# An AdaLN transformer block on eight cores: a new order of TensorE's products around the attention loop

**Trace summary.** How to read it: one execution, slowest core, us unless ns; L and a number is a source line. 1 busy time by engine, 2 the same in 40 slices (tenths; PEclk the granted TensorE clock), 3 DMA queues, 4 the chain that set the end, 5 groups by cost and what they waited for, 6 DMA issues and landing times.

```text
span 275.2 us, 5318 instructions; the slowest of 8 cores (266.9 to 275.2 us)
## 1 busy us (share of the span) xinstructions
PE 240.6 (87%) x1756; PEld 211.7 (77%) x1756; DVE 191.1 (69%) x307; ACT 140.9 (51%) x235; POOL 56.6 (21%) x40
## 2 busy tenths in 40 slices
PE   0086798399989799979999999999999999999994
PEld 0085677278666667769999899898999989999982
DVE  1499999498787433679797848888678756672254
ACT  2267572437758457767693635735447444641200
POOL 5033835717257660600000000000000000000000
PEclk9999999779999759999999999999999999999998
DMA  5999678979979924224579646774844667000002
GB/s 132 243 303 319 204 213 235 286 232 234 212 204 196 388 87 152 76 80 139 195 194 363 235 177 191 264 236 152 285 133 131 220 213 242 6 0 2 0 2 76
DMA packets 16299, 49.90 MB, mean 181 GB/s; under 512 B 1808, under 2 KB 3088, under 8 KB 16272
## 3 DMA queue, kind: packets, MB, share of 16 engines
q1 hardware_dynamic: 16272, 49.55, 58.8%
HBM read 45.88 MB, written 3.67 MB: 180 GB/s over the span
## 4 chain that ended last, share of the span: by engine, by line
PE 66%; DMA 15%; DVE 5%; ACT 4%; issue 4%; SPq 3%; POOL 2%; DVEq 0%; ACTq 0%; POOLq 0%
PE ps L1114 18%; PE ps L1115 18%; PE ps L1116 18%; DMA raw<-in_pieces 6%; DMA stk<-qk_scratch 5%; DMA qk_scratch<-qkh 4%; PE ps L1266 2%; PE ps L1205 2%; SPq L311 2%; PE ps L1207 1%; POOL w_lo L358 1%; PE ps L1302 1%; DVE w_lo L682 1%; DVE probs L765 1%; ACT stk L493 1%
## 5 line engine op out<-in xcount | busy, mean ns | idle before, releaser
L1114 PE MATMUL ps<-hx,w_hi 128*128 128x256 f32 (+1 forms) x280 | 79.8, 285 | 0.9 <-DVE w_lo L682 0.9
L1115 PE MATMUL ps<-hx,w_hi 128*128 128x256 f32 (+1 forms) x280 | 79.5, 284 | 0.0
L1116 PE MATMUL ps<-hx,w_lo 128*128 128x256 f32 (+1 forms) x280 | 79.5, 284 | 0.0
L682 DVE TENSOR_TENSOR w_lo<-raw,w_hi 128x1024 fp32r<-128x1024 f32 x55 | 68.8, 1291 | 8.3 <-ACT w_hi L456 7.9
L456 ACT ACTIVATE w_hi<-raw 128x1024 fp32r<-128x1024 f32 (+1 forms) x62 | 61.4, 1034 | 13.1 <-PE ps L1116 5.6
L1114 PEld LDWEIGHTS ps<-hx,w_hi 128*128 128x128 f32 x280 | 52.6, 188 | 2.3 <-issue 1.4
L1115 PEld LDWEIGHTS ps<-hx,w_hi 128*128 128x128 f32 x280 | 52.6, 188 | 0.9
L1116 PEld LDWEIGHTS ps<-hx,w_lo 128*128 128x128 f32 x280 | 52.6, 188 | 0.5
L554 ACT ACTIVATE stk<-probs 128x512 fp32r<-128x512 f32 x16 | 10.1, 631 | 44.5 <-DVE probs L835 44.5
L1116 PE MATMUL ps<-w_hi,stk 128*128 128x512 f32 x72 | 28.5, 396 | 0.0
L1115 PE MATMUL ps<-w_lo,stk 128*128 128x512 f32 x64 | 25.3, 396 | 0.0
(11 more groups left out here) (205 smaller groups left out, 445.5 us busy)
## 6 DMA issues: line engine op xcount, KB each, us to landing
raw<-in_pieces SPq DMA_DIRECT2D x72, 512.0 KB, 5.1
qk_scratch<-qkh SPq DMA_DIRECT2D x8, 384.0 KB, 6.1
stk<-qk_scratch SPq DMA_DIRECT2D x6, 256.0 KB, 5.3
stk<-qk_scratch SPq DMA_DIRECT2D x3, 384.0 KB, 4.4
xv<-in_x SPq DMA_DIRECT2D x4, 256.0 KB, 5.6
trig<-in_trig SPq DMA_DIRECT2D x1, 768.0 KB, 8.9
stk<-qk_scratch SPq DMA_DIRECT2D x6, 128.0 KB, 5.7
hx<-qk_scratch SPq DMA_DIRECT2D x2, 256.0 KB, 8.3
```

Source lines behind the costliest of these rows:

```text
L682: V.tensor_tensor(*split_low(dve, k)).then_inc(lo_dve, 1)
L1114: mm(out_ap, l_hi, r_hi, start=start and n == 0, stop=False)
L1115: mm(out_ap, l_hi, r_lo, start=False, stop=False)
L1116: last = mm(out_ap, l_lo, r_hi, start=False, stop=stop and n == len(parts) - 1)
```

**Starting point.**

| what | before |
|---|---|
| time, median of 3 runs (lowest to highest) | 276.99 us (275.41 to 277.3) |
| profiled execution | 276.71 us, span 275.2 us on core 2 (all cores 266.9 to 275.2) |
| busy in the span: TensorE, VectorE, ScalarE, GpSimd | 240.6, 191.1, 140.9, 56.6 us |
| mean granted TensorE clock of core 2 | 0.965 |
| shares of the chain that ended last | TensorE 66%, DMA 15%, VectorE 5%, ScalarE 4%, issue 4% |
| VectorE split of a weight piece (L682), mean | 1291 ns |
| gate rows on TensorE (L1135) | start 68.53 us and 69.98 us, 1.02 and 1.10 us, 0.42 us idle before the second pair |
| ScalarE between group 3's exponentials, 104.17 to 108.85 us | idle 0.59, 0.56 and 0.59 us |
| ScalarE, one weight piece at the loop's end; four modulation halves | 1.05 us; 1.71 us |

**Task.**

```python
mod = (silu(c) @ wmod).reshape(4, 6, 1, 512)
sa, ca, ga, sb, cb, gb = (mod[:, i] for i in range(6))
ga, gb = (sign(g) * maximum(abs(g), 0.25) for g in (ga, gb))
h = layernorm(x) * (1 + ca) + sa
x = x + ga * attention(h)          # 16 heads of 32, rotary q and k, causal softmax, W_out
h = layernorm(x) * (1 + cb) + sb
x = x + gb * experts(h)            # routing weights; 8 gated FFNs, 2 of them with low-rank parts
```

**Patch.** The gate rows 8 and 9 move from ahead of the loop into its second pass, the rows 10 and 11 behind the output projection's middle chunks; they use another PSUM bank. Value tiles 1 and 2 and the projection of group 3 move forward, `max_transpose(0)` into the middle of value tile 3. ScalarE's pieces 7, 8 and 10 are placed between exponentials of groups 2 and 3, and so are the scalings of modulation pieces 10 and 11. The order of pieces, of scratch transfers, and of rotations, maxima and folds on VectorE and GpSimd changes with it. Smaller edits are left out: modulation pieces 8 and 9 and then 10 and 11 are kept in `gates[:, 1]` and `gpos` in place of `mod_sum` (`mod_part`), `value_tile` takes a function to call halfway, and GpSimd folds pieces 10 and 11 behind its splits 8 and 9.

```diff
@@ -112,7 +112,7 @@
-SEQ = MODS[0:4] + WEIGHTS[0:6] + MODS[4:12] + WEIGHTS[6:]
+SEQ = MODS[0:4] + WEIGHTS[0:6] + MODS[4:10] + WEIGHTS[6:10] + MODS[10:12] + WEIGHTS[10:]
 PLACE = {p: i for i, p in enumerate(SEQ)}
@@ -327,10 +333,13 @@
                 sp.dma_start(masks[:, :], dram["masks"]).then_inc(mask_in, 16)
-                pieces_in(14, 15)
                 stack(0)
-                pieces_in(15, 18)
-                stack(1)
+                for part in range(2):
+                    stack_out(1, part)
+                pieces_in(14, 16)
+                for part in range(2):
+                    stack_in(1, part)
+                pieces_in(16, 18)
                 for part in range(2):
@@ -407,22 +416,21 @@
                 fold(4)
+                times_cos(1)
                 fold(5)
-                times_cos(1)
                 qk_low(1)
                 fold(6)
+                times_cos(2)
                 fold(7)
-                times_cos(2)
+                qk_low(2)
+                times_cos(3)
                 fold(8)
+                qk_low(3)
                 fold(9)
-                qk_low(2)
-                fold(10)
-                fold(11)
-                times_cos(3)
-                qk_low(3)
                 wait_stage(pool, ("qk", 3))
...
+                pool.wait_ge(mod_folded, 8)
                 pool.wait_ge(qk_lo_done, NG)
@@ -493,15 +505,21 @@
-                def scale_mod(m):
+                def scale_mod(m, halves=range(2)):
...
                     wait_raw(act, MODS[m])
-                    if m >= 4:
+                    if 4 <= m < 8:
                         act.wait_ge(mod_done, m - 3)
+                    elif m >= 10:
+                        act.wait_ge(gate_done, 1)
                     w = chunked(raw[:, PLACE[MODS[m]] % NRAW, :], NC)
-                    for h in range(2):
-                        nc.scalar.activation(mod_sum[:, m % 4, h, :], w[:, 2 * h, :], ACT.Copy, scale=scT[:, 2 * h:2 * h + 1])\
+                    for h in halves:
+                        nc.scalar.activation(mod_part(m, h), w[:, 2 * h, :], ACT.Copy, scale=scT[:, 2 * h:2 * h + 1])\
                           .then_inc(mod_scaled, 1)
+                def copy_gate(q):
+                    act.wait_ge(mod_done, 10 + 2 * q)
+                    nc.scalar.activation(gates[:, q, :], ps[:, BQ, :], ACT.Copy).then_inc(gate_copied, 1)
@@ -573,35 +591,39 @@
                 scale_mod(4)
+                values(0)
+                qk_high(0)
                 scale_mod(5)
-                values(0)
                 high(5)
-                qk_high(0)
+                values(1)
                 add_bias(1)
...
                 scale_mod(7)
-                values(1)
+                values(2)
                 qk_high(1)
                 add_bias(2)
+                table_of(ACT.Exp)
+                qk_high(2)
                 scale_mod(8)
+                add_bias(3)
                 scale_mod(9)
-                values(2)
-                qk_high(2)
-                scale_mod(10)
-                scale_mod(11)
-                table_of(ACT.Exp)
-                add_bias(3)
                 max_rows(0)
                 values(3)
-                for q in range(2):
-                    act.wait_ge(mod_done, 10 + 2 * q)
-                    nc.scalar.activation(gates[:, q, :], ps[:, BT + q, :], ACT.Copy).then_inc(gate_copied, 1)
                 exps(0, range(0, 2))
...
                 exps(0, range(2, 6))
-                for g, pieces in ((1, (6, 7)), (2, (8, 9)), (3, (10,))):
+                PIECE_BEHIND = {(2, 2): 7, (2, 4): 8, (3, 2): 10}
+                for g, pieces in ((1, (6,)), (2, (9,)), (3, ())):
                     max_rows(g)
-                    exps(g, range(6))
+                    exps(g, range(2))
+                    if g == 1:
+                        copy_gate(0)
+                    for n in range(2, 6):
+                        if g == 3:
+                            scale_mod(10 + (n - 2) // 2, [n % 2])
+                        exps(g, [n])
+                        if (g, n) in PIECE_BEHIND:
+                            high(PIECE_BEHIND[g, n])
                     o_high(g - 1)
@@ -612,6 +634,7 @@
                     if t == 0:
+                        copy_gate(1)
                         high(EARLY - 2)
@@ -893,8 +916,8 @@
                 low(2)
+                rotate(0)
                 low(3)
-                rotate(0)
                 low(4)
@@ -902,26 +925,28 @@
                 sum_mod(7)
-                maxima(0, range(0, 3))
                 rotate(2)
+                maxima(0)
+                split_maxima(0)
+                modulation(1)
                 sum_mod(8)
+                maxima(1, range(0, 3))
+                rotate(3)
+                maxima(1, range(3, 6))
+                split_maxima(1)
                 sum_mod(9)
-                maxima(0, range(3, 6))
-                split_maxima(0)
-                sum_mod(10)
-                sum_mod(11)
-                modulation(1)
-                rotate(3)
-                maxima(1)
-                split_maxima(1)
-                gate(0)
                 for g in range(NG):
...
                             maxima(g + 2, range(n, n + 1 if n < 3 else 6))
+                        if g == 0 and n == 0:
+                            gate(0)
                     if g + 2 < NG:
                         split_maxima(g + 2)
+                    if g == NG - 2:
+                        sum_mod(10)
+                        sum_mod(11)
                     o_low(g)
@@ -1131,8 +1156,11 @@
                     q, half = divmod(m - 8, 2)
-                    pe.wait_ge(v_done, 3 + q)
-                    mm(ps[:, BT + q, half * MH:(half + 1) * MH], ones[:, :], mod_sum[:, m % 4, 0, :], start=True, stop=True)\
+                    if q:
+                        pe.wait_ge(gate_copied, q)
+                    else:
+                        pe.wait_ge(qk_read, 2 * NG)
+                    mm(ps[:, BQ, half * MH:(half + 1) * MH], ones[:, :], mod_part(m, 0), start=True, stop=True)\
                         .then_inc(mod_done, 1)
@@ -1218,7 +1248,7 @@
                     else:
-                        pe.wait_ge(gate_copied, k + 1)
+                        pe.wait_ge(v_done, 3 + k)
                     bank = ps[:, BT + k % 2, :]
@@ -1377,30 +1407,32 @@
-                for g in range(3):
-                    qk_tile(g)
-                    if g == 2:
-                        pe.wait_ge(mask_in, 16)
-                        pe.wait_ge(mod_read, 1)
-                        mod_columns(4)
-                        mod_columns(5)
-                        for n in range(3):
-                            scores(0, n)
-                    value_tile(g)
+                qk_tile(0)
+                value_tile(0)
+                value_tile(1)
+                qk_tile(1)
+                value_tile(2)
+                qk_tile(2)
+                pe.wait_ge(mask_in, 16)
+                pe.wait_ge(mod_read, 1)
+                mod_columns(4)
+                mod_columns(5)
+                for n in range(3):
+                    scores(0, n)
+                qk_tile(3)
                 for n in range(3, 6):
...
                 mod_columns(7)
-                qk_tile(3)
-                max_transpose(0)
-                value_tile(3)
-                for m in range(8, 12):
-                    mod_row(m)
+                value_tile(3, lambda: max_transpose(0))
...
                         scores(g + 1, n)
+                        if n == 0 and g == 1:
+                            mod_row(8)
+                            mod_row(9)
                     weighted(g, 0)
@@ -1414,10 +1446,14 @@
                     project(t, range(1, NC - 1))
+                mod_row(10)
+                mod_row(11)
                 for t in range(NQ):
...
                     keep_busy(BV, pause)
+                    if t:
+                        pe.wait_ge(gate_copied, 2)
                     for c in range(NC):
...
                             pe.wait_ge(xn_done, NT + 2 * t + c // 2 + 1)
```

More of the change, by code:

```diff
@@ L170, in adaln_program, with mod_part @@
         late_ht = flat_probs[:, 8 * MH:8 * MH + 2 * S].rearrange("p (a n) -> p a n", a=2)
+        def mod_part(m, h):
+            if m < 8:
+                return mod_sum[:, m % 4, h, :]
+            return (gates[:, 1, :] if m % 2 else gpos[:, :])[:, h * MH:(h + 1) * MH]
         ht_of = lambda c: ht[:, c, :] if c < 2 else late_ht[:, c - 2, :]
@@ L362, in fold @@
                     pool.wait_ge(mod_summed, 2 * (m + 1))
-                    nc.gpsimd.tensor_tensor(mod_sum[:, m % 4, 0, :], mod_sum[:, m % 4, 0, :], mod_sum[:, m % 4, 1, :], ALU.add)\
+                    nc.gpsimd.tensor_tensor(mod_part(m, 0), mod_part(m, 0), mod_part(m, 1), ALU.add)\
                       .then_inc(mod_folded, 1)
@@ L442, in _ @@
                 pool.wait_ge(mx_lo_done, NG)
-                for k in range(8, NW):
+                low(8)
```

(10 more changed lines are left out.)

**Effect.** The kernel now needs 1.6% more time.

The changed kernel takes 281.49 us (median of 4 runs, 280.75 to 282.64) where the kernel before, in the same comparison, takes 277.14 us (275.41 to 277.81): a ratio of 1.0156, 95% interval 1.0107 to 1.0206. It is slower, and the time lies outside the predicted range.

A forecast was written before the change was run, and what follows sets the result against it. Up to about 110 us, TensorE was taken to be held by the queries' and keys' round trip through scratch memory. The terms 8 - 3.5 - 1 were given as 3.5 to 4.5 us gained: 272.8 us, range 267.5 to 277.5.

The forecast's parts named there:

- The loop would start some 8 us sooner: Ahead of the loop: value tile 2, group 0's earlier round trip, moved gate rows and part of the lost clock gain 8 us.
- the first wait: TensorE's wait for `stk` before a group's first scores, mostly around 47 to 53 us; value tile 2 fills 2.8 us.
- Rotation 3 behind the maxima would only cost part of the gain: Group 3's trip starts 4 to 5 us sooner instead of 8; TensorE waits the rest before group 3's scores.
- Late gate rows and the pieces between exponentials: Behind group 3's scores, pieces between group 3's exponentials and two late gate rows give back about 1 us.
- On the other side: Rotation 3 lands group 3's `stk` 3 us later, gate 0 holds the maxima: 280 us; slower by over 1% 0.15.
- The sum, 8 - 3.5 - 1: Earlier loop start, less the part lost at group 3, less late pieces and gate rows: 3.5 to 4.5 us gained, once.

**Why the prediction was wrong.**

The main cause of the slowdown: the loop's early start is lost inside its first two passes. Moving rotation 3 behind three maxima of group 1 put it into a chain through VectorE's and ScalarE's lists that starts at TensorE's own scores and ends at TensorE, so that TensorE waited 4.3 to 4.8 us for an exponential, and much of that pass ran at a lowered clock. With that move alone made in the kernel before, the wait appeared there on every core (4.84 us), and the cores' mean span rose from 270.1 to 275.5 us. The gate's VectorE steps in the second pass come second: with them cut to one (the gate's sign and absolute value left out), that pass fell from 13.2 to 10.7 us.

- *The loop would start some 8 us sooner.* It did, by 6.7 us (69.3 to 62.6 us, mean of the cores). Value tile 2 and the earlier trip of group 0 filled the first wait: TensorE's wait for `stk` from 20 to 125 us fell from 7.5 to 3.1 us on the slowest core. This mechanism was right and its size nearly so.
- *Rotation 3 behind the maxima would only cost part of the gain, as a wait ahead of group 3's scores, and group 3's trip would still start 4 to 5 us sooner.* This is the step that failed. The trip started no sooner: its split ran at 71.9 us where it had run at 71.8 (mean of the cores). And the price was not paid at group 3's scores, where TensorE did not wait at all (before, only the slowest core had waited there, for 1.85 us), but in the first pass: ScalarE's list has group 3's split ahead of the third exponential, in both kernels. With rotation 3 early that order costs nothing; behind the maxima, which need TensorE's scores of group 1, it makes the exponential wait for 5.8 us though its own input is there. The first pass went from 9.3 to 18.0 us: 5.5 us more idle time and 3.1 us more busy time, as the mean clock in it fell from 1.00 to 0.73. Not all of that is this chain: on three cores the clock had fallen before it, in or behind waits of 2.3 to 3.6 us for group 1's `stk`, and with no wait for that `stk` on any core the pass was 1.0 us shorter. I followed rotation 3 forward to its own consumer and did not ask what else stands behind that consumer in its list.
- *Late gate rows and the pieces between exponentials would cost about 1 us.* The stretch where they lie, from the fourth pass to the second norm, grew by 0.9 us, which fits, though no run separates the two. But the gate rows 8 and 9 brought the first gate's four VectorE steps (2.6 us with their gaps) into the second pass, ahead of a maximum that TensorE's scores need. Before, they ran at 78.30 to 80.86 us, mostly while TensorE was at the weighted sums. The second pass grew by 4.4 us: 2.7 us is the wait for that maximum, seen on all eight cores, 0.9 us the gate rows themselves on TensorE, the rest mostly the clock (0.87).
- *On the other side: rotation 3 lands group 3's data later, and gate 0 in VectorE's list holds the maxima, 280 us.* The time came close to this. Its second half is what happened in the second pass; its first half named the right move and the wrong wait, so that the number came so near is in part luck. I gave a slower kernel a chance of 0.15; it was part of the likeliest case.
- *The sum, 8 - 3.5 - 1, and what undoing shows.* By its own terms it gives 3 to 4 us and not 3.5 to 4.5; the step above, not this, turned the sign. With rotation 3 put back first, the split put behind the six exponentials and the gate cut to one step, the cores came to 271.8 us against 269.3 for the kernel before: still 2.5 us more. So even without the chain and the gate steps the head start of 7 us was not kept. Waits for the transfers of groups 1 and 2 (1.4 and 1.6 us), a wait of 1.96 to 1.99 us on seven cores for the split of the maxima, and a lower clock (0.94 and 0.83 in the two passes) stood in its place; what each is worth was not tested. With two modulation pieces moved ahead of group 1's trip, so that its read follows its write directly, and the chain left in, the mean span stayed where it was (277.2 against 277.1 us); the loop then started 2.0 us later, behind a longer wait for group 0's `stk` on four cores.

**What to carry to other kernels.**

When an operation moves back in an engine's list, do not stop at the operation that needs its result: look at everything that stands behind that consumer in the consumer's own list, on every engine, up to the engine that sets the pace. A chain such as this one (scores, maxima, rotation, split, exponential, scores) does not deadlock, but TensorE stood still for 4.84 us until it was through. And where a stage is started earlier, ask of every transfer that it uses whether that, too, comes earlier; what is gained at the entrance of a loop is worth only what the loop's later inputs allow.

**What the hardware showed beyond that.**

A wait cost TensorE more than its own length. In the kernel before with rotation 3 alone moved, 4.1 us more of idle time in the first pass came with 2.7 us more of busy time for the same products; in the changed kernel 5.5 us came with 3.1 us. On the slowest core of the changed kernel the granted clock was 1.00 up to 68 us and 0.50, the 1.2 GHz level, from 69 to 80 us, behind 6 us (62 to 68) in which TensorE had been busy for 2.56; a 128x256 product of the transposed scores took 0.55 us there against 0.35 us at full clock. From 80 to 90 us, where TensorE was busy for 7.72 us, it was back at 0.91. The Trainium skill's page "TensorE: Matmul & The Clock Gate" (section "Part 1: The HAM clock gate (the "warmup" mystery)") says that the array's clock is gated to half when TensorE has been idle and released by activity; these stretches agree. The reverse showed as well: with the first gate's VectorE steps cut to one, 2.1 us less VectorE time (gaps counted) gave the second pass back 2.5 us, as its clock rose from 0.87 to 1.00.

A small step can also take long for what runs beside it. With the three edits together, one of the two 128x8 steps in which VectorE splits group 1's maxima took 1.58 to 1.76 us on all eight cores, where it takes 0.17 us in the changed kernel, and ended within 0.1 us of a GpSimd product of 128x768 (1.80 us) that had started before it.
